# A graph attention layer: the shift made by POOL, the softmax in three bursts, short index rows by ScalarE, tile ends turned by TensorE

**Profile.** One profiled execution on the slowest core, in us unless ns is written; L12 is line 12 of the kernel. 1 busy time (PEld: TensorE's weight loads), 2 busy tenths in 40 slices (PEclk: granted clock), 3 DMA queues, 4 the chain that ended last, 5 costly groups with the idle time before them and its releaser, 6 DMA issues.

```text
span 911.1 us, 17460 instructions
## 1 busy us (share of the span) xinstructions
PE 836.9 (92%) x6307; PEld 787.5 (86%) x6307; DVE 794.8 (87%) x1837; ACT 544.5 (60%) x1166; POOL 601.7 (66%) x508
## 2 busy tenths in 40 slices
PE   0599999999999999999999999999999999999951
PEld 0589999899998998999999999999899998998930
DVE  3698989989989999999898998999989989999861
ACT  1366666667666666666666666666666566666510
POOL 3555557677676776776777777777676686776452
PEclk9999999999999999999999999999999999999975
DMA  5355466566666666666667676676666676766562
GB/s 176 97 179 180 154 195 190 166 190 178 191 192 178 200 191 182 200 189 184 202 181 193 198 189 188 179 208 189 186 200 183 193 200 181 195 200 177 125 87 20
DMA packets 76638, 161.35 MB, mean 177 GB/s; under 512 B 16373, under 2 KB 42088, under 8 KB 76552
## 3 DMA queue, kind: packets, MB, share of 16 engines
q1 hardware_dynamic: 46514, 109.77, 37.5%
q0 software_dynamic: 28352, 48.89, 23.9%
q10 hardware_dynamic: 1686, 1.58, 0.6%
HBM read 98.30 MB, written 64.31 MB: 178 GB/s over the span
## 4 chain that ended last, share of the span: by engine, by line
PE 77%; DVE 12%; ACT 5%; DMA 3%; issue 1%; POOL 1%; SPq 1%; DVEq 0%; POOLq 0%; ACTq 0%
PE ps_y L1154 17%; PE ps_kv L1169 9%; PE ps_y L1159 9%; PE ps_hT L1142 8%; PE ps_y L1161 4%; PE ps_kv L1191 4%; PE ps_kv L1174 4%; PE ps_hT_edge L1114 4%; PE ps_sums L1200 4%; PE ps_q L1169 4%; PE ps_q L1174 3%; PE ps_kv L1194 2%; DVE hT_low L870 2%; DVE bn L889 2%; PE ps_e L1132 2%; ACT edge_normed L642 2%
## 5 line engine op out<-in xcount | busy, mean ns | idle before, releaser
L529 POOL DMA_INDIRECT x_edge<-in_x,tile_rows x196 | 204.6, 1044 | 182.8 <-PE ps_e L1132 127.9
L649 ACT ACTIVATE normed<-x_in,shift,rstd 128x256 f32<-128x256 f32 x391 | 221.4, 591 | 0.0
L1154 PE MATMUL ps_y<-w_qs_high,hT_high 128*128 128x256 f32 (+1 forms) x782 | 218.4, 302 | 0.0
L1154 PE MATMUL ps_y<-w_qs_low,hT_high 128*128 128x256 f32 (+1 forms) x782 | 202.3, 281 | 0.0
L543 POOL DMA_INDIRECT out_rows<-final,tile_rows x98 | 160.3, 1636 | 36.1 <-issue 21.6
L870 DVE TENSOR_TENSOR hT_low<-ps_hT,hT_high 128x512 fp32r<-128x512 f32 x196 | 133.7, 682 | 40.2 <-ACT hT_high L669 39.0
L521 POOL TENSOR_TENSOR rstd<-var_eps,minus_half 128x6 f32<-128x6 f32 x98 | 133.4, 1361 | 42.5 <-DVE var_eps L892 40.7
L1159 PE MATMUL ps_y<-w_qs_high,hT_low 128*128 128x256 f32 (+1 forms) x782 | 155.5, 280 | 0.0
L907 DVE TENSOR_TENSOR x_in<-ps_y,x_in 128x512 f32<-128x512 f32 x196 | 133.7, 682 | 18.6 <-PE ps_y L1161 18.4
L1154 PEld LDWEIGHTS ps_y<-w_qs_low,hT_high 128*128 128x128 f32 (+1 forms) x782 | 147.7, 189 | 0.0
L1154 PEld LDWEIGHTS ps_y<-w_qs_high,hT_high 128*128 128x128 f32 (+1 forms) x782 | 147.6, 189 | 0.0
(11 more groups left out here) (153 smaller groups left out, 1770.2 us busy)
## 6 DMA issues: line engine op xcount, KB each, us to landing
x_in<-in_x SPq DMA_DIRECT2D x97, 512.0 KB, 6.0
out_rows<-x_in SPq DMA_DIRECT2D x97, 512.0 KB
dst_row<-dst_table SPq DMA_DIRECT2D x98, 64.0 KB, 5.2
x_edge<-in_x,tile_rows POOLq DMA_INDIRECT x196, 5.1
e_in<-in_edge_attr,tile_rows POOLq DMA_INDIRECT x98, 4.8
out_rows<-final,tile_rows POOLq DMA_INDIRECT x98
final<-dst_table SPq DMA_DIRECT2D x7, 56.0 KB
x_in<-in_x SPq DMA_DIRECT2D x1, 336.0 KB
```

What stands on the lines that cost most here:

```text
L529: pool.indirect_dma_start(out=to, out_offset=None, in_=table[:, :], in_offset=bass.IndirectOffsetOnAxis(ap=tile_rows[:, n, k:k + 1], axis= ...
L649: done = act.activation(normed[0:p, j, :], x_in[n % XR][0:p, j, :], ACT.Relu, scale=rstd[r][0:p, 2 + j:3 + j], bias=shift[r][0:p, 2 + j:3 ...
L1154: pe.matmul(at, hT[pair][:, k, c, 0:p], w_qs[part][:, c, D:2 * D], start=c == 0 and part == 0, stop=False)
```

**Old kernel.**

| | us |
|---|---|
| median of 3 runs (911.85 to 913.79) | 911.96 |
| the profiled execution, its own time | 912.94 |
| its span | 911.1 |
| TensorE busy (share of the span) | 836.9 (92%) |
| VectorE busy | 794.8 (87%) |
| ScalarE busy | 544.5 (60%) |
| POOL busy | 601.7 (66%) |

**Task.**

```python
h = jnp.maximum(_layernorm(x), 0.0)
q, k, v = h @ Wq + bq, h @ Wk + bk, h @ Wv + bv        # rows split into 8 heads
e = edge_attr @ We
k_j = k[src] + e
v_j = v[src] + e
alpha = jnp.sum(q[dst] * k_j, axis=-1) / jnp.sqrt(32.)
amax = segment_max(alpha, dst)
ex = jnp.exp(alpha - amax[dst])
alpha = ex / segment_sum(ex, dst)[dst]
out = segment_sum(v_j * alpha[:, :, None], dst)
out = out + h @ Ws + bs
x = x + out
```

**Change tried.** Four parts. (1) POOL makes `less_mean` = -1 * mean and `shift` = less_mean * rstd right after rstd; VectorE makes no shift, `var_eps` has two buffers, and the edge statistics wait for the shift of the step before. (2) The reciprocal and the shares of a group move from its step 1 to step 2 of VectorE, the turning back of the shares from step 2 to 3, and the weighing of a tile from 10 to 11 steps behind (`BEHIND`); 8 instead of 7 tiles are summed after the loop, and 10 instead of 8 scattered. (3) The three short rows of indices are loaded by ScalarE's queue, and the first loads of x are spread between the later table transfers. (4) The tiles' maxima and sums come to [head, tile] by seven products with slices of the identity into PSUM instead of a round trip through HBM, and VectorE merges them before the last tile's weights. The diff, cut to its core:

```diff
@@ -55,11 +55,11 @@
     VR = 2 * GT
     GROUPS = TILES // GT
     GH = GT * H
-    BEHIND = GT + 3
+    BEHIND = GT + 4
     STORED = 2
-    HURRY = TILES - 4
-    WEIGHED = HURRY - BEHIND + 7
+    HURRY = TILES - 3
+    WEIGHED = HURRY - BEHIND + 6
     RR = 4
...
@@ -246,17 +247,14 @@
         by_group = final[0:GH, TILES - GROUPS:TILES - GROUPS // 2, :]\
             .rearrange("p a d -> p (a d)").rearrange("p (g e) -> p g e", e=P)
         end_keys = final[0:H, TILES - 3, 0:2 * TILES].rearrange("p (t e) -> p t e", e=2)
-        end_rows = [x_in[0][0:TILES, e, :] for e in range(2)]
+        end_rows = [x_edge[1][0:TILES, e, :] for e in range(2)]
         scaled_rows = [normed[0:TILES, 2 * e:2 * e + 2, :].rearrange("p j d -> p (j d)")[:, 0:H * HD]
                        .rearrange("p (h c) -> p h c", c=HD) for e in range(2)]
-        fixed = x_in[2][0:TILES, 0, :]
-        small = x_in[1][0:H, :, :].rearrange("p j d -> p (j d)")
-        end_max = small[:, 0:2 * TILES].rearrange("p (t e) -> p t e", e=2)
-        end_sum = small[:, 2 * TILES:4 * TILES].rearrange("p (t e) -> p t e", e=2)
-        end_run = x_in[2][0:H, 1, 0:2 * TILES]
-        end_top = x_in[2][0:H, 2, 0:2 * TILES]
-        end_exp = x_in[2][0:H, 3, 0:2 * TILES]
-        fix_recip = x_in[2][0:TILES, 3, 2 * TILES:2 * TILES + H]
+        fixed = x_edge[0][0:TILES, 0, :]
+        fix_recip = x_edge[0][0:TILES, 1, 0:H]
+        end_max, end_sum = (edge_normed[0:H, k, 0:2 * TILES].rearrange("p (t e) -> p t e", e=2) for k in range(2))
+        end_run, end_top, end_exp = (e_in[r][0:H, 0:2 * TILES] for r in range(3))
+        ps_ends = ps_kv[0:H, 0:TILES * 4].rearrange("h (t g c) -> h g t c", t=GT, c=4)
         over = final[:, TILES - 1, 0:TILES]
         loop_rows = final[:, TILES - 1, TILES:2 * TILES]
...
@@ -411,14 +411,10 @@
                     sp.dma_start(out_groups[n], x_in[n % XR][:, :, :]).then_inc(s_store[u], 16)
             sp.wait_ge(s_fill, 5)
-            full = (TILES - 1) * P
-            for raw, given, at in ((raw_dst, dst, 0), (raw_next, dst, 1), (raw_src, src, 0)):
-                sp.dma_start(raw[0:TILES - 1, :], given[at:at + full].rearrange("(t p) -> t p", p=P))\
+            for raw, given, at in RAW:
+                sp.dma_start(raw[0:TILES - 1, :], given[at:at + FIRST].rearrange("(t p) -> t p", p=P))\
                     .then_inc(s_raw, 16)
-                sp.dma_start(raw[TILES - 1:TILES, 0:LAST_EDGES - at],
-                             given[at + full:E].rearrange("(t p) -> t p", t=1)).then_inc(s_raw, 16)
-            for n in range(AHEAD):
-                load_x(n)
+            load_x(0)
             sp.wait_ge(s_raw, 96)
             sp.wait_ge(s_iota, 1)
             sp.wait_ge(s_scaled, 1)
...
                 .then_inc(s_tables, 16)
+            load_x(1)
             sp.wait_ge(s_tables, 80)
             sp.wait_ge(s_flag, 1)
...
@@ -450,6 +447,7 @@
             for t in range(GT):
                 sp.dma_start(by_group[t * H:(t + 1) * H, :, :], by_tile[t].partition_broadcast(H))\
                     .then_inc(s_by_group, 16)
+            load_x(2)
             for m in range(RR):
                 load_row(m)
...
@@ -479,16 +477,6 @@
             sp.wait_ge(s_final, WEIGHED)
             for e, p in enumerate((0, P - 1)):
                 sp.dma_start(end_rows[e][0:WEIGHED, :], final[p:p + 1, 0:WEIGHED, :]).then_inc(s_end_rows, 16)
-            sp.wait_ge(s_end_max, GROUPS)
-            sp.wait_ge(s_end_sum, GROUPS)
-            sp.dma_start(ends_table.rearrange("(g a) c -> a g c", a=GH), ends_of[:, :, :]).then_inc(s_ends_out, 16)
-            sp.wait_ge(s_ends_out, 16)
-            by_head = ends_table.rearrange("(t h) c -> h t c", h=H)
-            for u in range(2):
-                sp.wait_ge(s_store[u], 16 * (TILES // 2))
-            with nc.allow_non_contiguous_dma(reason="maxima and sums of the tiles' ends by head, once"):
-                sp.dma_start(end_max, by_head[:, :, 0:2]).then_inc(s_ends_in, 16)
-                sp.dma_start(end_sum, by_head[:, :, 2:4]).then_inc(s_ends_in, 16)
             sp.wait_ge(s_final, TILES)
             for e, p in enumerate((0, P - 1)):
...
@@ -510,16 +498,21 @@
             pool.iota(raw_edge[:, :], pattern=[[1, P]], base=0, channel_multiplier=P).then_inc(s_iota, 1)
             pool.memset(ident[:, :], 0.0).then_inc(s_const, 1)
             pool.memset(minus_half[:, :], -0.5).then_inc(s_const, 1)
+            pool.memset(minus_one[:, :], -1.0).then_inc(s_const, 1)
             pool.memset(breaks[:, :, :], 0.0).then_inc(s_const, 1)
             pool.memset(end_breaks[:, :], 0.0).then_inc(s_const, 1)
-            pool.wait_ge(s_const, 4)
+            pool.wait_ge(s_const, 5)
             pool.affine_select(out=ident[:, :], in_=ident[:, :], compare_op=ALU.not_equal, fill=1.0,
                                base=0, pattern=[[-1, P]], channel_multiplier=1).then_inc(s_const, 1)
             def rstd_of(n):
                 pool.wait_ge(s_var, n + 1)
-                pool.tensor_tensor(rstd[n % AHEAD][:, :], var_eps[:, :], minus_half[:, :], ALU.pow)\
+                pool.tensor_tensor(rstd[n % AHEAD][:, :], var_eps[n % 2][:, :], minus_half[:, :], ALU.pow)\
                     .then_inc(s_rstd, 1)
+                pool.tensor_tensor(less_mean[n % 2][:, :], bn[n % 2][:, :, 1], minus_one[:, :], ALU.mult).then_inc(s_rstd, 1)
+                pool.wait_ge(s_rstd, 2 * n + 2)
+                pool.tensor_tensor(shift[n % AHEAD][:, :], less_mean[n % 2][:, :], rstd[n % AHEAD][:, :], ALU.mult)\
+                    .then_inc(s_shift, 1)
             def gather(n):
...
@@ -606,6 +599,10 @@
         @block.scalar
         def _(act):
+            act.wait_ge(s_fill, 5)
+            for raw, given, at in RAW:
+                act.dma_start(raw[TILES - 1:TILES, 0:LAST_EDGES - at],
+                              given[at + FIRST:E].rearrange("(t p) -> t p", t=1)).then_inc(s_raw, 16)
             act.wait_ge(s_raw, 96)
             for w, given in ((given_qs[:, :, 0:D], Wq), (given_qs[:, :, D:2 * D], Ws),
...
@@ -689,7 +686,7 @@
                 keys(n)
                 if b >= 0 and n % GT == 0:
                     turned_scores(b)
-                if b >= 0 and n % GT == 2:
+                if b >= 0 and n % GT == 3:
                     shares(b)
                 node_hT(n, 1)
...
@@ -715,7 +712,7 @@
             turned_scores(GROUPS - 1)
             exps(GROUPS - 1)
             shares(GROUPS - 1)
-            act.wait_ge(s_end_work, 3)
+            act.wait_ge(s_end_work, 6)
             act.activation(end_exp, end_exp, ACT.Exp, scale=SCALE).then_inc(s_end_exp, 1)
...
@@ -878,6 +875,7 @@
             def edge_statistics(n):
                 r = n % ER
                 dve.wait_ge(s_gath[r], 48 * (n // ER + 1))
+                wait(dve, s_shift, n - 1)
                 dve.bn_stats(bn[n % 2][:, 0:2, :].rearrange("p r s -> p (r s)"), in_turn(x_edge[r][:, :, :]))\
                     .then_inc(s_bn, 1)
@@ -889,15 +887,8 @@
                     dve.bn_stats(bn[n % 2][0:p, 2 + 2 * k:4 + 2 * k, :].rearrange("p r s -> p (r s)"),
                                  in_turn(x_in[r][0:p, 2 * k:2 * k + 2, :])).then_inc(s_bn, 1)
                 dve.wait_ge(s_bn, 3 * n + 3)
-                dve.tensor_scalar(var_eps[:, :], bn[n % 2][:, :, 2], 1 / D, EPS, ALU.mult, ALU.add)\
+                dve.tensor_scalar(var_eps[n % 2][:, :], bn[n % 2][:, :, 2], 1 / D, EPS, ALU.mult, ALU.add)\
                     .then_inc(s_var, 1)
-
-            def shifts(n):
-                r = n % AHEAD
-                dve.wait_ge(s_rstd, n + 1)
-                dve.scalar_tensor_tensor(out=shift[r][:, :], in0=bn[n % 2][:, :, 1], scalar=-1.0,
-                                         in1=rstd[r][:, :], op0=ALU.mult, op1=ALU.mult)\
-                    .then_inc(s_shift, 1)
             def y_add(n, pair):
...
@@ -972,6 +963,8 @@
                 dve.wait_ge(s_run_sum, b + 1)
                 dve.tensor_tensor_scan(seg_sum[:, ::-1], keep[:, P:0:-1], run_sum[:, ::-1], 0.0,
                                        ALU.mult, ALU.max).then_inc(s_seg_sum, 1)
+
+            def shares_of(b):
                 dve.wait_ge(s_seg_sum, b + 1)
                 dve.reciprocal(run_sum[:, :], seg_sum[:, :]).then_inc(s_recip, 1)
...
@@ -998,12 +991,12 @@
                     maxima(b)
                 if b >= 0 and n % GT == 1:
                     sums_of(b)
+                if b >= 0 and n % GT == 2:
+                    shares_of(b)
                 y_add(n, 0)
                 scores(n)
                 if n + 1 < TILES:
                     low_of_hT(n + 1)
-                if ahead < TILES:
-                    shifts(ahead)
                 y_add(n, 1)
                 for m in weighed_in(n):
...
@@ -1024,40 +1017,44 @@
             edge_statistics(0)
             node_statistics(0)
             edge_statistics(1)
-            shifts(0)
             node_statistics(1)
             low_of_hT(0)
-            shifts(1)
```

(72 more changed lines are left out.)

**After the run.** The kernel now needs 1.4% less time.

| | before | after |
|---|---|---|
| median, us | 911.97 (911.85 to 913.79) | 899.65 (899.08 to 900.47) |
| ratio | | 0.9861 (95%: 0.9844 to 0.9878) |
| span of the profiled execution, us | 911.1 | 897.3 |
| TensorE busy, us | 836.9 | 842.1 |

The change makes the kernel 12.3 us faster; the prediction said 17. The odd number is the last. Here it is busy 5.2 us longer.

The account below looks back on a forecast made before the run. TensorE was taken to bound the steady loop, chains of waits the start and end. Gains of 9 (loop), 3 (start) and 5.5 (end) less 0.5 (POOL's products) made 17 us, so 895 us, 8 in 10 between 888 and 902.

Parts of the forecast that it names:

- TensorE bounds the loop: Steady loop: TensorE is the bound; its one recurring wait is for hT_edge_low on VectorE, 11.6 us in 15 waits.
- The split burst brings 9 us: Steady loop: reciprocal and following product one step later halve VectorE's burst, shift leaves VectorE; 9 of 11.6 us gained.
- The start brings 3 us: Start: shift on POOL follows rstd at once, and index rows are issued by two queues; 3 us gained.
- POOL's scatters take over the end, which brings 5.5 us: End: HBM round trip goes, but POOL's scatters then bound it; only about 5.5 of 12 us gained.
- POOL's two products cost 0.5 us in all: Each step: POOL gets two 128x6 products; its waits for TensorE leave room, so 0.5 us charged in all.
- the 1.36 of the power: Loop, other side: products cost 1.36 us each, POOL's step passes TensorE's 8.6; about 990 us, or 920 if mostly hidden.
- The sum, 17 us: Whole kernel: 9 + 3 + 5.5 - 0.5 = 17 us gained, so 895 us.

**Why the prediction was right, and where its terms were not.**

The main cause of the measured gain is the softmax burst on VectorE: cut in two, it no longer holds up TensorE once per group of seven tiles. Done alone this took the kernel from 912.7 to 898.5 us, 14.2 us. What kept the whole change to 12.3 us (911.97 to 899.65) is a cost that the diff doesn't show as work: its small new tensors moved most of the others in SBUF, and matmuls that the diff doesn't touch then took longer. Those moves alone, with every instruction as before, made the kernel 6.6 us slower; the change with the other tensors put back took 894.7 us, 18.0 below before. That the forecast of 895 us came within 5 us of the measured time is partly luck: the gain that was counted too small and the cost that was left out are each about 5 us, and nearly cancel.

- *TensorE bounds the loop, and its wait for hT_edge_low (the low part of the turned edge rows, made by VectorE) is what can be gained.* Right. The wait went from 11.6 us to 0.7.
- *The split burst brings 9 us.* Too small by 5.2: 14.2 us alone. I took a part of the wait of 11.6 us for lost to other waits. None came up; from the first to the last turning of the edge rows the loop took 828.5 us before and 814.9 us with the bursts alone, 13.6 us less. The row of the wait shows less than that. With the bursts alone it fell by 10.2 us (11.6 to 1.4), and 2.4 us went from TensorE's busy time (836.9 to 834.5), where a wait on VectorE was not to be seen.
- *The start brings 3 us.* TensorE's first product of the edge rows came 2.4 us earlier, and putting the shift back on VectorE cost 2.5 us there, so it is the shift on POOL. Only 1.4 us of it reached the end (901.0 us with the shift on VectorE against 899.65), and the intervals of the two overlap. The index rows on two queues brought nothing that shows: they had landed at 10.3 instead of 10.9 us, but POOL began the first rstd at 27.51 instead of 26.91.
- *POOL's scatters take over the end, which brings 5.5 us.* The mechanism was right: the final scatter waits for the landing of the ten before it (886.63 us; VectorE had the corrected rows ready at 885.77, so that chain was only 0.9 us behind). From the last turning of edge rows to the end of the span it took 49.8 us before and 45.4 after, 4.4 us gained. The last of the ten scatters ended 1.9 us later against that mark, where one was counted. They stood nearly without a gap from the first, which had waited for the node rows to be stored (865.80 us). The two more of them took 3.7 us, and only 2.7 of that fell into a wait of POOL for VectorE's sums among the scatters of before (2.99 us, now 0.30 or little more). The merging of the tile ends on VectorE didn't hold them up: the one wait for VectorE above the 0.30 us of an issue, 0.53 us, comes 5 us before it.
- *POOL's two products cost 0.5 us in all.* Right in kind: 0.22 us each, not the 1.36 of the power, and without them the steps were the same 8.38 us.
- *The sum, 17 us.* The failing step is that the list of what is added held only instructions. It had no term for the addresses, and the runs show 4.9 to 5.7 us there (894.72 against 899.65 us with the tensors put back; 18.0 against 12.3 us gained, each against its own runs of before). Had the burst been counted at its 14.2 us, the same sum would have said 22.2, and 890 us. Nor is 17 a good sum for the change without its addresses, though that gained 18.0: by its trace the start brought 2.2 us, the loop 12.9 and the end 3.7, 18.8 us of the span in all, where 3, 8.5 (9 less 0.5) and 5.5 had been counted; that these come so near is luck too.

The Trainium skill, page "SBUF — State Buffer", section "Who interferes with whom", says that TensorE and ScalarE never wait on anyone. By that rule another engine's access isn't what made the matmuls longer. The runs show 283 to 284 ns instead of 280 from placement alone; whether another engine's access is what they met, no run shows. The traces speak both ways on ScalarE. From start to start of products between 200 and 800 us, in the kernel moved by 128 bytes those of the high parts took 123.8 ns while ScalarE was idle (117.1 before) and 117.7 beside its writing of the turned node rows (118.0 before); in the changed kernel those with `hT_low` took 120.0 ns while it was idle (118.2 before) and 123.3 beside that writing (117.8 before). Some matmuls got longer with ScalarE idle, so its accesses aren't all of it.

What stays open: which tensor matters and why. The place modulo 64 bytes is ruled out (a shift of 128 bytes, which keeps it, gave 920.4 us), and so is the total allocated (the change with its new tensors allocated last takes as much and has the short steps). A slower read of a matmul's own moved operand can't be all of it: the bias product grew from 280 to 283 ns, and neither of its operands had moved. Two kernels that share the addresses of `hT` to `edge_normed`, with `x_in` and `normed` in different places, had the same steps of 8.36 us and the same longer matmuls, which points to the former.

**What to carry to other kernels.**

Where TensorE is the bound, compare the length of an ordinary step, and the mean of one matmul, before and after every change: waits that vanish can be paid back in matmuls that are 1% longer, and no view of waits shows it. Allocate new small tensors last, so that a change is measured without moving the others; then try moves on purpose, as a change by themselves. Burst work of a second engine that feeds the bound engine is worth spreading where the bound engine's wait comes back with the burst, as here once per group of seven tiles.

**What the runs showed of the hardware.**

- With most SBUF tensors shifted by 96 bytes and the instructions unchanged, the step of 8.30 us took 8.38 us; with 128 bytes it took 8.36 us. Turnings (128x128) didn't change (274 ns each). Of the float32r products with 256 columns, those with `hT_low` grew from 280 to 283 ns at 96 bytes and not at all at 128; those of the high parts grew from 302 to 303 ns at 96 bytes and to 304 at 128.
- The place of no single tensor was varied by itself. The three placements tried beside that of before were all slower, so the kernel before may have been lucky in its own.
- POOL's product of 128x6 float32 takes 0.22 us, its power of the same size 1.36 us.
- POOL has little room left after the change: the two neighbouring scatters of its timeline below (between them the issues, three gathers and three operations) lie 8.13 us apart, against steps of 8.38, and no two in the steady loop lie closer than 8.12.

```profile
430.22 1.66 POOL L536 DMA_INDIRECT out_rows<-final,tile_rows  x1 [1.67 <-issue]
432.18 1.07 POOL L522 DMA_INDIRECT x_edge<-in_x,tile_rows  x1 [0.30 <-issue]
...
438.35 1.65 POOL L536 DMA_INDIRECT out_rows<-final,tile_rows  x1 [0.63 <-issue]
```
